# Recurrence products beside the experts in another order: row turns between products by halves, no scan finished in bulk, square sums two steps behind the squares

## What was changed

Three things change in the list. Turns cost 1.5 in place of 0.95. The four turns of a batch's first half stand among the last four projections of the batch before, whose order is now by halves. The four of the second half stand between the first f and c projections, the four of row half 0 first, then those of half 1. Three things change in the walk: a step takes at most 8.2; a `sums` is held until two steps after its square's step; and a `due` of an unfinished scan ends the step's list in place of forcing the scan.

```diff
+            def proj(o, w, c, h):
+                return ("proj", o, w, c, h), 2.7
+
+            def turn(o, t):
+                return ("turn", o, t), 1.5
+
             for o in range(batches + 1):
-                if o and o < batches:
-                    for t in range(NT):
-                        yield ("turn", o, t), 0.95
...
+                elif o < batches:
+                    for w in range(2):
+                        if w:
+                            yield ("due", o - 1, 1), 0
+                        for c in range(2):
+                            yield proj(o, w, c, 0)
+                            yield turn(o, 4 + 2 * w + c)
+                    for w in range(2):
+                        for c in range(2):
+                            yield proj(o, w, c, 1)
...
                     if o:
                         yield ("due", o, 0), 0
-                    for c in range(2, 4):
-                        for h in range(2):
-                            yield ("proj", o, 2, c, h), 2.7
+                    more = o + 1 < batches
+                    yield proj(o, 2, 2, 0)
+                    yield proj(o, 2, 3, 0)
+                    if more:
+                        yield turn(o + 1, 0)
+                    yield proj(o, 2, 2, 1)
+                    if more:
+                        yield turn(o + 1, 1)
+                        yield turn(o + 1, 2)
+                    yield proj(o, 2, 3, 1)
+                    if more:
+                        yield turn(o + 1, 3)
                     if o == batches - 1:
                         yield ("gap",), 20.0
                         yield ("due", o, 1), 0
...
-                while todo and (e is None or spent + todo[0][1] / 2 <= allowed + busy):
+                while todo and (e is None or spent + todo[0][1] / 2 <= min(allowed + busy, 8.2)):
+                    if todo[0][0][0] == "sums" and s - squared.get(todo[0][0][1:], s) < 2:
+                        break
+                    if todo[0][0][0] == "due" and e is not None and todo[0][0][1:] not in done:
+                        break
...
                                 done[x[0], x[1]] = s
+                                squared[x[0], x[1]] = s + 1
```

More of the change, by code:

```diff
@@ L1247, in stream @@
                     yield ("sums", o - 1, 0), 0.9
-                if o < batches:
+                if o == 0:
                     for w in range(2):
@@ L1251, in stream @@
                             for h in range(2):
[L1252 to L1255, removed]
+                                yield proj(o, w, c, h)
+                                if (w, c, h) == (0, 0, 0):
                                     yield ("cols", batches - 1), 0.9
+                elif o < batches:
[8 more added lines that the diff above has]
+                            yield proj(o, w, c, 1)
                 else:
@@ L1272, in stream @@
                         for h in range(2):
-                            yield ("proj", o, 2, c, h), 2.7
+                            yield proj(o, 2, c, h)
                     for w in range(2):
@@ L1276, in stream @@
                             for h in range(2):
-                                yield ("proj", o, w, c, h), 2.7
+                                yield proj(o, w, c, h)
                     if o:
                         yield ("due", o, 0), 0
-                    for c in range(2, 4):
-                        for h in range(2):
-                            yield ("proj", o, 2, c, h), 2.7
+                    more = o + 1 < batches
[10 more added lines that the diff above has]
+                        yield turn(o + 1, 3)
                     if o == batches - 1:
@@ L1298, in schedule @@
             ready, find_at = {}, {}
-            cols_at, zmul_wait, gates, gates_at = {}, {}, deque(), {}
+            cols_at, zmul_wait, gates, gates_at, squared = {}, {}, deque(), {}, {}
             def previous(og):
```

## The program it belongs to

```python
xn = layernorm(x)
# recurrence, along the 1024 rows of a batch
r = silu(xn @ Wr);  f = sigmoid(xn @ Wf);  c = silu(xn @ Wc)
h[s] = f[s] * h[s-1] + (1 - f[s]) * c[s]        # associative scan
y = r * rmsnorm(h, ln_scale) @ Wo
# experts: top 8 of 64, 128 slots each, added with the routing weight
out[token] += weight * (silu(xb @ w_gate[e]) * (xb @ w_up[e])) @ w_down[e]
x = x + y + out
```

## Where the time went without the edit

| | us |
|---|---|
| median of 3 runs | 3428.03 |
| lowest and highest run | 3421.15, 3428.65 |
| the profiled execution, its own time | 3419.29 |
| its span (first to last instruction) | 3417.1 |
| its expert steps: start of step 0, end of step 63's last transpose | 2672.49, 3389.76 |

### Its profile

How to read it: one execution, slowest core, us unless ns; L and a number is a source line. 1 busy time by engine, 2 the same in 40 slices (tenths; PEclk the granted TensorE clock), 3 DMA queues, 4 the chain that set the end, 5 groups by cost and what they waited for, 6 DMA issues and landing times. The chain is left out here.

```text
span 3417.1 us, 45950 instructions
## 1 busy us (share of the span) xinstructions
PE 3156.6 (92%) x16426; PEld 2458.4 (72%) x16426; DVE 1780.5 (52%) x3865; ACT 1258.1 (37%) x2829; POOL 1610.9 (47%) x1410
## 2 busy tenths in 40 slices
PE   5999999899999989999998999999968799998996
PEld 3778787777778777877777787787736567676764
DVE  5455556655555555555566656555536453424431
ACT  3344444434434343443334344333333222332322
POOL 2356657634554653364455336445522334443442
PEclk8999999999999999999999999999979899999998
DMA  7432323353222234211122421112064568685867
GB/s 214 155 117 99 105 90 105 118 176 111 81 90 93 93 114 151 97 65 69 62 81 96 151 98 64 68 62 74 29 218 155 150 169 234 183 221 167 212 182 151
DMA packets 219392, 424.78 MB, mean 124 GB/s; under 512 B 22432, under 2 KB 103072, under 8 KB 217120
## 3 DMA queue, kind: packets, MB, share of 16 engines
q1 hardware_dynamic: 200608, 377.79, 32.9%
q0 software_dynamic: 18560, 44.05, 7.0%
HBM read 311.09 MB, written 110.69 MB: 123 GB/s over the span
## 5 line engine op out<-in xcount | busy, mean ns | idle before, releaser
L776 POOL TENSOR_SCALAR probs<-probs,comb 128x512 f32<-128x512 f32 (+3 forms) x384 | 222.1, 587 | 1017.4 <-DVE comb L725 1017.2
L897 ACT ACTIVATE probs<-score_ps,neg_max 128x640 f32<-128x640 f32 (+7 forms) x512 | 374.8, 739 | 481.5 <-DVE neg_max L731 481.5
L731 DVE TENSOR_REDUCE neg_max<-score_ps 128x2 f32<-128x256 f32 (+7 forms) x256 | 347.3, 1356 | 114.1 <-PE score_ps L1025 113.3
L781 POOL TENSOR_TENSOR probs<-probs 128x512 f32<-128x512 f32 (+3 forms) x384 | 384.5, 1016 | 10.7
L785 POOL TENSOR_TENSOR out_root<-out_root,neg_half 128x16 f32<-128x16 f32 x128 | 372.7, 2912 | 4.8 <-DVE out_root L708 4.8
L820 ACT ACTIVATE attT<-turn_ps 128x512 fp32r<-128x512 f32 (+3 forms) x384 | 189.3, 493 | 470.1 <-PE turn_ps L934 467.9
L633 DVE TENSOR_TENSOR layer_sum<-product_ps,layer_sum 128x512 f32<-128x512 f32 x384 | 262.9, 685 | 30.5 <-PE product_ps L40 24.5
L1022 PE MATMUL score_ps<-keys_all,queries_all 64*128 64x512 f32 (+3 forms) x2304 | 278.0, 364 | 0.0
L620 DVE TENSOR_TENSOR attT<-turn_ps,attT 128x512 fp32r<-128x512 f32 (+3 forms) x384 | 212.8, 554 | 106.8 <-ACT attT L820 104.0
L678 DVE SCALAR_TENSOR_TENSOR hidden<-gate_tanh,product_ps 128x512 f32<-128x512 f32 x128 | 88.1, 688 | 312.8 <-ACT gate_tanh L862 312.8
L1022 PEld LDWEIGHTS score_ps<-keys_all,queries_all 64*128 64x128 f32 x2304 | 187.3, 186 | 67.6 <-issue 31.1
(11 more groups left out here) (280 smaller groups left out, 7297.2 us busy)
## 6 DMA issues: line engine op xcount, KB each, us to landing
w_qk<-weights_split SPq DMA_DIRECT2D x48, 512.0 KB, 4.5
w_gate<-weights_split SPq DMA_DIRECT2D x48, 512.0 KB, 3.3
w_up<-weights_split SPq DMA_DIRECT2D x48, 512.0 KB, 3.6
w_down<-weights_split SPq DMA_DIRECT2D x48, 512.0 KB, 6.5
e_gate_up<-in_w_gate_dram SPq DMA_DIRECT2D x64, 384.0 KB, 3.6
e_gate_up<-in_w_up_dram SPq DMA_DIRECT2D x64, 384.0 KB, 4.7
e_down<-in_w_down_dram SPq DMA_DIRECT2D x64, 384.0 KB, 3.9
values_by_head<-hidden_split SPq DMA_DIRECT2D x32, 512.0 KB, 3.3
```

The costliest lines, as they stand in the source:

```text
L731: dve.tensor_reduce(nmax[:, i % 2, :], score_tile(i % NT), AX.X, ALU.max, negate=True)\
L776: pool.tensor_scalar(PR[:, r, 1, c], PR[:, r, 1, c], comb[:, i % 4:i % 4 + 1], 1.0, ALU.mult, ALU.mult)\
L781: pool.tensor_tensor(PR[:, r, 0, c], PR[:, r, 0, c], PR[:, r, 1, c], ALU.add).then_inc(s_comb, 1)
L897: act.activation(PR[:, i % 2, q, 0:(j + 1) * P], score_tile(j)[:, q, :], ACT.Exp, bias=nmax[:, i % 2, q:q + 1], accum_out=sums[:, i % 16, ...
```

## Timing with the edit

The edit saved 0.98% of the run time.

The changed kernel takes 3395.03 us (median of 4 runs, 3384.84 to 3397.22), the one before 3428.09 beside it (3421.15 to 3428.65): ratio 0.9902, 95% interval 0.9879 to 0.9926, so 33 us faster. The forecast was 3390 (3368 to 3412), 38 faster.

What follows compares the result with a forecast made beforehand. PE was taken as the bound, apart from 79 us lost to waits and low clock. Gains of 53.8, less 12 for the bare run, plus 25.3 less 28.7 for the end, gave 38 off 3428: 3390 us, range 3368 to 3412.

Steps and rivals of the forecast that it cites:

- step 5: First sums, moved here from step 4: PE stalls 5.3 us for the square, some 2.9 of low clock follow, 8.2 lost.
- steps 6 to 8: Steps with nothing to hide the spread scan on DVE: 1.5 us lost a step, 4.5 together.
- steps 17, 18: A projection stands last in step 17, so `e_hidden` is late behind the scan's first operation: 5.4 us lost.
- bare run: Steps 52 to 63, twelve without recurrence items on PE: 6.0 us each in place of 4.99, 12 lost.
- the end, in all: From step 63 to the span's end, with the last batch's sums and outputs run alone: 56 us, 27.3 before.
- Steps 11 and 41 have the first output behind zsplit, 1.5 each: First output waits behind zsplit in these two steps: 1.5 us lost each, nothing gained or lost against before.
- In steps 24 and 50 it comes first: 0: The late projection stands first in these two steps, so nothing is lost there.
- 6 to 7 us a step: Sign of being right: steps 6 to 8 take 6 to 7 us each, with DVE ahead.
- 5 to 7 us apart: Sign of being right: twelve gate-up products in a row 5 to 7 us apart from about 3250 on.
- rival A: Scatter chain slows the bare run to 9.5 to 10 us a step: 3432 to 3438 us, kernel slower; chance 0.09.
- The cap: Limit of 8.2 a step: at most three products a step, as before, so 0 lost.
- Rival C: Last batch not exposed, as the gap passes or the end hides it; 28.7 not paid: 3361 us; chance 0.05.

Runs made afterwards that it cites:

- only_list: The kernel before with the new order of the list alone, no cap and no holding rules: 3395.64 us, ratio 0.9919 to the kernel before.
- only_walk: The kernel before with the two holding rules of the walk alone, old list and no cap: 3411.32 us, ratio 0.9968 to the kernel before.
- sums_three: The changed kernel with sums held until three steps after their square's step, not two: 3424.79 us, ratio 1.0005 to the kernel before.
- scan_later: The changed kernel with the cap not applied to gaps, plus scan (0,1) starting one step later: 3391.80 us, ratio 0.9899 to the kernel before.
- only_cap: The kernel before with only the cap of 8.2 a step: 3438.55 us, ratio 1.0036 to the kernel before.
- gap_through: The changed kernel with the cap not applied to a gap entry: 3381.00 us, ratio 0.9873 to the kernel before.
- scan_next: The changed kernel with a scan starting at the earliest in the step after its last c projection: 3397.79 us, ratio 0.9933 to the kernel before.
- square_first: The changed kernel with the cap not applied to gaps, plus POOL doing a step's square before its gates: 3372.75 us, timed again 3382.51.
- sums_earlier: The changed kernel with the cap not applied to gaps, plus second-group sums put two projections earlier: 3380.79 us, ratio 0.9851 to the kernel before.
- gap_again: The changed kernel with the cap not applied to gaps, timed a second time: 3376.86 us, ratio 0.9851 to the kernel before.

## Review

### Why the prediction was right, and where its sizes were off

**The plan** walked is the plan that ran. With that the places of most losses were known, and the largest gains are where they were put: turns parted (shown by only_list, no wait on `xn_again`), the bulk scan and the early sums (only_walk).

**Us lost, forecast and measured:**

| place | forecast | after |
|---|---|---|
| step 4 | 0 | 1.5 |
| step 5 | 8.2 | 8.5 |
| steps 6 to 8 | 4.5 | 1.8 |
| step 11 | 1.5 | 2.8 |
| steps 17, 18 | 5.4 | 6.4 |
| step 21 | 1.1 | 1.5 |
| steps 24, 25 | 0 | 2.4 |
| step 33 | 1.0 | 1.0 |
| step 39 | 2.2 | 1.9 |
| steps 41, 42 | 1.5 | 3.5 |
| bare run | 12 | 13.5 |
| the end, in all | 56 | 55.7 |

The forecast column without the end sums to 37.4, the measured one to 44.8; with the end, 7.1 of the 8.0 us by which the sum was too high stand here. The other 0.9 is in steps 2 and 3, late by half a microsecond each. That the medians came within 5 us of the forecast is in part luck: from step 0 on the trace gained 30.4 of the 38.4, and the runs of this one version lie 12 us apart.

**The mis-sized terms.** "Steps 11 and 41 have the first output behind zsplit, 1.5 each" and "In steps 24 and 50 it comes first: 0": these places lost 8.7 together, 5.7 more. The waits were 1.06 in steps 11 and 41 and 0.5 in steps 24 and 42, and the granted clock was under full where most was lost (0.90 over step 11, 0.89 over steps 25 and 41). In step 24 the projection did come first, at no loss; the wait of 0.51 came behind the sums, the last item of that step, and the prediction had no term for it. "I take 1.5 a step" for steps 6 to 8 was too much: of the 6 to 7 us a step that it named as a sign, steps 6 and 7 show nothing lost, and step 8 took 6.74 (`e_hidden` 1.32 late).

**Step 5** was right in size and in what stood late: the square came 4.26 us after PE had been ready (5.3 forecast), and low clock followed. The total (8.5, 8.2 forecast) is near because two errors cancel: a shorter wait, and 4.3 lost behind it in place of 2.9. Its reason is wider than the prediction had it. POOL and DVE in steps 4 and 5 of the changed kernel, and the like DVE operations of step 33:

```profile
2702.49 9.16 POOL L1815 TENSOR_TENSOR forget_up<-forget_up 128x512 f32<-128x512 f32 x8
2711.61 2.33 POOL L1868 TENSOR_TENSOR forget<-forget 128x1024 f32<-128x1024 f32 x1
2713.90 4.91 POOL L1873 TENSOR_TENSOR read_gate<-read_gate,cell 128x2048 f32<-128x2048 f32 x1
```
```profile
2711.62 2.81 DVE L1656 TENSOR_TENSOR cell<-scan_diff,cell 128x256 f32<-128x256 f32 x1
2714.47 4.58 DVE L1652 TENSOR_TENSOR scan_diff<-cell 128x128 f32<-128x128 f32 x1
2718.97 0.34 DVE L1765 TENSOR_TENSOR e_hidden<-e_silu,gu_ps 128x192 f32<-128x192 f32 x1
...
3060.81 0.63 DVE L1656 TENSOR_TENSOR cell<-scan_diff,cell 128x256 f32<-128x256 f32 x1
3061.48 0.37 DVE L1652 TENSOR_TENSOR scan_diff<-cell 128x128 f32<-128x128 f32 x1
```

The gates were as long as taken (9.16; 8.42 in the earlier trace rows). But DVE is held up too: an operation that takes 0.63 us elsewhere lasts until just after POOL's square, one of 0.37 until just after its zmul. So `e_hidden` comes late in step 5 whatever becomes of the sums. With the sums there PE doesn't wait for it; without them it does (6.82), which is why sums_three found the loss again and scan_later, which parts the engines, halved it.

**The bare run**: 6.2 a step, 6.0 forecast, "between the two". That the size held is luck: the forecast slowed every step a little by traffic, and the run shows six of the eleven at 4.98 to 5.10 and three at 9.82, 8.90 and 7.45, so the sign "5 to 7 us apart" didn't come. In these three PE waits for gathered rows (2.87, 1.98, 2.18), not for `y_out` as rival A had it, and they hold 11.2 of the 13.5 lost; the other 2.2 are behind the last scan, in steps 54 and 55. Putting gathers ahead of scatters takes 4.0 off. The Trainium skill (DMA: Bandwidth & Descriptors, "Specifications") has a limit of about 358 GB/s per core; by the estimate from it, 4.9 us a step, nothing would have been lost. No run here moved more than 261 GB/s in such a stretch, at a DMA share of 0.92. Why gathers come late besides the scatters ahead of them isn't settled; from issue to landing they take 6.6 us there (median), 5.6 in the steps before.

**The cap**: "at most three products a step; 0" was right up to step 51, and the gap that "never passes" was its price: 12.9 us in only_cap, 11.3 on the way back in gap_through; 28.7 were charged for the end, 28.4 measured. Rival C's mechanism was thus the better kernel, and its 3361 too low: it took off the 28.7 and left out that 25.3 us of PE work go back among the experts (3381.00 and 3376.86 measured).

### What to carry to other kernels

A limit on what a step may take must not be applied to entries that only let time pass: here it turned a spacer into a wall, and hid 11 to 13 us of a change that was otherwise good. Ask of every moved item what stands ahead of it on each in-order engine, not on the one it is moved on: a scatter ahead of gathers, a scan's first operation ahead of a split, and a scan operation ahead of `e_hidden` each held up work that was ready. Where the waits that remain are a few microseconds each, a rule that shifts every later item by a step moves them more than it removes them, as sums_three, scan_next and scan_later did. Mending such places one by one is what is left to try; square_first and sums_earlier, two such edits, gained nothing either.

### What the runs showed of the hardware

- A DVE operation with two inputs can last as long as the POOL operation beside it: 4.58 us in place of 0.37, ending at 2719.05, just after POOL's zmul at 2718.81; POOL's eight gate products took 9.16 us beside a scan, 4.85 without. That the gates suffer was expected, that DVE does by a factor of twelve was not. The Trainium skill (SBUF — State Buffer, "Who interferes with whom") says that a VectorE instruction with two SBUF inputs and a GpSimd one that reads SBUF contend for a port pair locked by one at a time; the trace agrees.
- The same wait of PE doesn't always cost the same behind it: the first output among experts waited 2.02 us in gap_again, in square_first and in sums_earlier, and its step took 13.39, 11.81 and 11.81 us, at a granted clock of 0.87, 1.00 and 1.00. In sums_earlier a further wait in the next step (1.24, `e_hiddenT`) then cost 1.5 of it again.
- The median of one version moved by 4 us from one batch of runs to the next (3381.00, 3376.86), that of another by 10 the other way (3372.75, 3382.51). A difference of 8 us between versions, each timed once and in different batches, isn't shown by that.
